# GpSimd taken out of the last two attention blocks and given the ternary weights; the short last FFN tile packed to a whole one

## The diff under test

Three things change. In the last two blocks `share` is 0: VectorE subtracts all 1024 columns of a step, and TensorE's first half waits for VectorE. The nine passes over the weights (`ternary`) move from VectorE, where they stood between the token tiles of the projection stage, to GpSimd, which begins the bias additions and then these passes when its part of the third block from the end is done. In the FFN the sixth tile of each group holds the last 64 columns of w1 and of w2 side by side as one tile of 128, made by one set of matmuls; in `down` the upper and lower parts of these 64 hidden columns lie on the two halves of the partitions, against a copy of the 64 rows of w3 on either half.

```diff
 POOLW = (448, 448)
-LASTW = 512
 FCH = [(i * P, min(P, FF - i * P)) for i in range((FF + P - 1) // P)]
+HALF = FF % P
+LASTF = len(FCH) - 1
 OC = NH * DV // P
...
         WT = sb("WT", [P, 2 * DC * FF + len(FCH) * D], fp16)
-        W1Q = WT[:, 0:DC * FF].rearrange("p (c n) -> p c n", c=DC)
-        W2Q = WT[:, DC * FF:2 * DC * FF].rearrange("p (c n) -> p c n", c=DC)
+        W12 = WT[:, 0:2 * DC * FF].rearrange("p (c n) -> p c n", c=DC)
+        W1Q, W2Q = W12[:, :, 0:FF], W12[:, :, FF:2 * FF]
         W3Q = WT[:, 2 * DC * FF:].rearrange("p (c n) -> p c n", c=len(FCH))
...
             "wq_in", "k_tab_in", "q_tab_in", "id_in", "bo_in", "wo_in"))
+        rw_dup = sem("rw_dup")
         rw_in = [sem(f"rw_in{i}") for i in range(3)]
...
             "k_in", "k_ones", "amax_d", "aall_p", "vscale", "v_hi", "vp_ready"))
-        (wabs, wsum, wgam, w_tern) = map(sem, ("wabs", "wsum", "wgam", "w_tern"))
+        (wabs, wsum, wgam, tern_p, w_tern) = map(sem, ("wabs", "wsum", "wgam", "tern_p", "w_tern"))
...
+        def hidden(f):
+
+            return slice(HALF, P) if f == LASTF else slice(0, P)
+
         def kv_of(b):
...
-            return POOLW[(t + 1) % 2 if t else 1] if t < STEPS * (NB - 2) else LASTW
+            return POOLW[(t + 1) % 2 if t else 1] if t < STEPS * (NB - 2) else 0
...
                 later_loads(b - 1)
+
+            sp.wait_ge(wabs, 3)
+            sp.dma_start(RW3[HALF:P, (FF // P) * D:], w3t[(FF // P) * P:, :]).then_inc(rw_dup, 16)
...
                 pool_block(b)
-            pool_block(NB - 2)
-
-            pool_block(NB - 1)
...
                 nc.gpsimd.tensor_tensor(XS[:, n, :], XS[:, n, :], BO[:, :], ALU.add).then_inc(bo_p, 1)
+
+            def ternary(i, raw, q):
+
+                nc.gpsimd.tensor_scalar(raw, raw, WS[:, 12 + i:13 + i], -1.0, ALU.mult, ALU.max).then_inc(tern_p, 1)
+                pool.wait_ge(tern_p, 2 * i + 1)
+                nc.gpsimd.tensor_scalar(raw, raw, 1.0, 12582912.0, ALU.min, ALU.add).then_inc(tern_p, 1)
+                pool.wait_ge(tern_p, 2 * i + 2)
+                nc.gpsimd.tensor_scalar(q, raw.rearrange("p (c n) -> p c n", c=q.shape[1]), -12582912.0, None,
+                                        ALU.add).then_inc(w_tern, 1)
+
+            pool.wait_ge(wgam, 1)
+            ternary(0, RW1, W1Q)
+            ternary(1, RW2, W2Q)
+            pool.wait_ge(rw_dup, 16)
+            ternary(2, RW3, W3Q)
...
-            w_abs = (W1Q, W2Q, W3Q)
+            w_abs = (WT[:, 0:DC * FF], WT[:, DC * FF:2 * DC * FF], WT[:, 2 * DC * FF:])
...
                     act.wait_ge(rw_zero, 1)
-                nc.scalar.activation(w_abs[m].rearrange("p c n -> p (c n)").bitcast(bf16), (RW1, RW2, RW3)[m],
+                nc.scalar.activation(w_abs[m].bitcast(bf16), (RW1, RW2, RW3)[m],
                                      ACT.Abs, accum_out=WS[:, m:m + 1]).then_inc(wabs, 1)
...
                     act.wait_ge(o_ready, 4 * (j - 1))
-                rows = FCH[f][1]
-                nc.scalar.copy(HP[0:rows, j % 2, 0, f, :], HD[0:rows, i % 4, :]).then_inc(hh_a, 1)
+                nc.scalar.copy(HP[hidden(f), j % 2, 0, f, :], HD[hidden(f), i % 4, :]).then_inc(hh_a, 1)
...
                 if i < NG:
-                    rows = FCH[i % len(FCH)][1]
+                    f = i % len(FCH)
                     act.wait_ge(g_ready, i + 1)
...
                         act.wait_ge(hid_d, i - 1)
-                    nc.scalar.activation(SG[0:rows, i % 2, :], PS[0:rows, 2 * (i % 3), :],
+                    nc.scalar.activation(SG[hidden(f), i % 2, :], PS[0:FCH[f][1], 2 * (i % 3), :],
                                          ACT.Sigmoid).then_inc(sig_a, 1)
...
                                         ALU.subtract).then_inc(ct_d, 1)
-
-            def ternary(i, k):
-                raw, q = ((RW1, W1Q), (RW2, W2Q), (RW3, W3Q))[i]
-                if k == 0:
-                    need(step(nc.vector.tensor_scalar(raw, raw, WS[:, 12 + i:13 + i], -1.0, ALU.mult, ALU.max)))
-                elif k == 1:
-                    need(step(nc.vector.tensor_scalar(raw, raw, 1.0, 12582912.0, ALU.min, ALU.add)))
-                else:
-                    nc.vector.tensor_scalar(q.rearrange("p c n -> p (c n)"), raw, -12582912.0, None,
-                                            ALU.add).then_inc(w_tern, 1)
...
             normalise(NB - 1)
-            TERNARY = dict(zip((1, 2, 4, 5, 6, 8, 9, 10, 12), itertools.product(range(3), range(3))))
             for n in range(NT):
...
                     norm_low(n // 4 - 1)
-                if n in TERNARY:
-                    ternary(*TERNARY[n])
...
                 j, f = divmod(i, len(FCH))
-                rows = FCH[f][1]
                 dve.wait_ge(hh_a, i + 1)
-                nc.vector.tensor_tensor(HP[0:rows, j % 2, 1, f, :], HD[0:rows, i % 4, :], HP[0:rows, j % 2, 0, f, :],
+                low = HP[0:HALF, j % 2, 0, f, :] if f == LASTF else HP[:, j % 2, 1, f, :]
+                nc.vector.tensor_tensor(low, HD[hidden(f), i % 4, :], HP[hidden(f), j % 2, 0, f, :],
                                         ALU.subtract).then_inc(hl_d, 1)
...
                     norm_low(NC - 1)
-                rows = FCH[i % len(FCH)][1]
+                f = i % len(FCH)
                 dve.wait_ge(sig_a, i + 1)
...
                     dve.wait_ge(hl_d, i - 3)
-                nc.vector.tensor_tensor(HD[0:rows, i % 4, :], SG[0:rows, i % 2, :], PS[0:rows, 2 * (i % 3) + 1, :],
+                gate = PS[hidden(f), 2 * (i % 3) + (0 if f == LASTF else 1), :]
+                nc.vector.tensor_tensor(HD[hidden(f), i % 4, :], SG[hidden(f), i % 2, :], gate,
                                         ALU.mult).then_inc(hid_d, 1)
...
-                pe.wait_ge(r_pool, STEPS * b + s + 1)
+                if share(STEPS * b + s):
+                    pe.wait_ge(r_pool, STEPS * b + s + 1)
+                else:
+                    pe.wait_ge(r_dve, STEPS * b + s + 1)
                 product(b, s, 0)
...
                 j, f = divmod(i, len(FCH))
-                h0, rows = FCH[f]
+                h0 = FCH[f][0]
                 tok = slice(j * 512, (j + 1) * 512)
...
                     pe.wait_ge(hid_d, i - 2)
-                for w, wq in enumerate((W1Q, W2Q)):
+                for w in range(1 if f == LASTF else 2):
+                    at = h0 if w == 0 else FF + HALF + h0
                     for c in range(DC):
                         for k, part in enumerate((T2H, T2L)):
-                            last = nc.tensor.matmul(PS[0:rows, 2 * (i % 3) + w, :], wq[:, c, h0:h0 + rows],
+                            last = nc.tensor.matmul(PS[:, 2 * (i % 3) + w, :], W12[:, c, at:at + P],
                                                     part[:, c, tok], start=(c == 0 and k == 0),
...
                         pe.wait_ge(o_sb, n - 1)
-                    for f, (_, rows) in enumerate(FCH):
-                        for k in range(2):
-                            last = nc.tensor.matmul(PS[:, 6 + n % 2, 0:D], HP[0:rows, j % 2, k, f, i * P:(i + 1) * P],
-                                                    W3Q[0:rows, f, :], start=(f == 0 and k == 0),
-                                                    stop=(f == len(FCH) - 1 and k == 1))
+                    for f in range(len(FCH)):
+                        for k in range(1 if f == LASTF else 2):
+                            last = nc.tensor.matmul(PS[:, 6 + n % 2, 0:D], HP[:, j % 2, k, f, i * P:(i + 1) * P],
+                                                    W3Q[:, f, :], start=(f == 0 and k == 0), stop=f == LASTF)
                     last.then_inc(o_ready, 1)
...
         "w1t": np.ascontiguousarray(arr("ffn_w1").T),
-        "w2t": np.ascontiguousarray(arr("ffn_w2").T),
+        "w2t": np.ascontiguousarray(np.roll(arr("ffn_w2").T, FF % P, axis=1)),
         "w3t": np.ascontiguousarray(arr("ffn_w3").T),
```

## The computation

```python
def _quantize(w):
    gamma = jnp.mean(jnp.abs(w))
    return jnp.clip(jnp.round(w / (gamma + EPS)), -1.0, 1.0)
def _bitlinear(x, w):
    return jnp.matmul(x, _quantize(w).T)
...
scores = jnp.einsum('bkgqd,bkld->bkgql', qg, k) / D_K ** 0.5
probs = jax.nn.softmax(scores, axis=-1)
ctx = jnp.einsum('bkgql,bkle->bkgqe', probs, v)
...
x = x + attention(_layernorm(x)) @ W_out + b_out          # x: 1 x 2048 x 256
x1 = _bitlinear(_layernorm(x), w1)                        # w1, w2: 704 x 256
x2 = _bitlinear(_layernorm(x), w2)
hidden = jax.nn.sigmoid(x1) * x2
x = x + _bitlinear(hidden, w3)                            # w3: 256 x 704
```

## The kernel as it stood

| what | us |
| --- | --- |
| time, median of 3 runs (1161.04 to 1162.31) | 1161.5 |
| the profiled execution's own time | 1160.7 |
| its span on the core | 1158.9 |
| attention's last value product ends, projection stage begins | at 1019.0 |
| first matmul of the FFN's `up` | at 1087.8 |

### One profiled run, no edit

The page is one execution under the profiler, slowest core; times in us unless marked ns, Lnnn a source line. Parts: engine busy times, 40 slices in busy tenths (PEclk is TensorE's granted clock), DMA queues, the critical chain, the costliest instruction groups (busy, mean ns, idle before and its releaser), DMA issues.

```text
span 1158.9 us, 29895 instructions
## 1 busy us (share of the span) xinstructions
PE 1107.0 (96%) x11322; PEld 779.2 (67%) x11322; DVE 1021.0 (88%) x2291; ACT 899.5 (78%) x1239; POOL 535.0 (46%) x566
## 2 busy tenths in 40 slices
PE   4869999999999999999999999999999999788998
PEld 2427777777777777777777777777777776577654
DVE  5778999999999999999999999999999998868864
ACT  5478888888888888888888888888888889632442
POOL 3645555555555555555555555555555554540000
PEclk9979999999999999999999999999999999999999
DMA  6341111233310000000000000000000000000001
GB/s 188 107 116 34 27 34 33 36 38 39 69 53 27 2 2 2 2 2 16 2 2 2 2 2 2 1 3 2 2 1 2 2 2 2 2 1 1 1 23 51
DMA packets 24052, 27.15 MB, mean 23 GB/s; under 512 B 6628, under 2 KB 21156, under 8 KB 23588
## 3 DMA queue, kind: packets, MB, share of 16 engines
q1 hardware_dynamic: 23908, 25.24, 9.2%
HBM read 18.22 MB, written 6.82 MB: 22 GB/s over the span
## 4 chain that ended last, share of the span: by engine, by line
PE 87%; DVE 5%; ACT 4%; issue 2%; POOL 1%; DMA 0%; DVEq 0%; ACTq 0%; POOLq 0%
PE PS L1083 39%; PE PS L1074 18%; PE PS L1050 10%; PE PS L1060 10%; PE PS L1252 4%; PE PS L1214 2%; PE PS L1265 2%; PE PS L1203 1%; DVE KA L774 1%; DVE PR L822 1%; ACT PF L478 1%; ACT PF L565 1%; POOL PR L434 1%; PE PS L1023 0%; DVE AB L730 0%
## 5 line engine op out<-in xcount | busy, mean ns | idle before, releaser
L434 POOL TENSOR_TENSOR PR<-PF 128x448 f16<-128x448 f32 (+1 forms) x512 | 482.6, 943 | 456.4 <-DVE PR L822 456.4
L1083 PE MATMUL PS<-VP,PF 128*128 128x129 f16 x4096 | 559.6, 220 | 5.5 <-POOL PR L434 5.4
L1083 PE MATMUL PS<-VP,PR 128*128 128x129 f16 x4096 | 556.9, 219 | 0.0
L565 ACT ACTIVATE PF<-PS 128x1024 f32<-128x1024 f32 x512 | 523.9, 1024 | 6.3 <-PE PS L1074 6.2
L822 DVE TENSOR_TENSOR PR<-PF 128x576 f16<-128x576 f32 (+1 forms) x512 | 446.0, 871 | 48.2 <-ACT PF L565 46.3
L1083 PEld LDWEIGHTS PS<-VP,PR 128*128 128x128 f16 x4096 | 399.9, 98 | 101.3 <-issue 0.3
L1083 PEld LDWEIGHTS PS<-VP,PF 128*128 128x128 bf16 x4096 | 400.3, 98 | 54.2 <-POOL PR L434 9.6
L541 ACT ACTIVATE AB<-PS 128x512 f32<-128x512 f32 x512 | 306.7, 599 | 98.4 <-DVE MX L730 68.5
L730 DVE CUSTOM_DVE_ANT_0 AB<-PS,AB 128x512 f32<-128x512 f32 x512 | 348.2, 681 | 22.1 <-PE PS L1060 18.6
L1074 PE MATMUL PS<-QC,KA 99*128 99x512 bf16 x1024 | 306.1, 380 | 4.3 <-ACT PF L565 3.3
L1050 PE MATMUL PS<-KB,QC 96*128 96x512 bf16 x256 | 99.5, 389 | 10.1 <-DMA KB<-uv_parts 3.9
(11 more groups left out here) (122 smaller groups left out, 732.9 us busy)
## 6 DMA issues: line engine op xcount, KB each, us to landing
QC<-MPT SPq DMA_DIRECT2D x252, 0.8 KB
q_parts<-PT SPq DMA_DIRECT2D x8, 384.0 KB, 3.4
QC<-q_parts SPq DMA_DIRECT2D x24, 128.0 KB, 4.7
XS<-x_dram SPq DMA_DIRECT2D x4, 512.0 KB, 6.2
out_dram<-XS SPq DMA_DIRECT2D x16, 128.0 KB, 1.7
QC<-q_parts SPq DMA_DIRECT2D x48, 32.0 KB, 1.9
QC<-q_parts SPq DMA_DIRECT2D x24, 64.0 KB, 2.8
KA<-k_parts SPq DMA_DIRECT2D x6, 192.0 KB, 4.0
```

The costliest lines, as they stand in the source:

```text
L434: nc.gpsimd.tensor_tensor(PR[:, s % 4, 0:width], PF[:, s % 4, 0:width], PHI[:, s % 4, 0:width], ALU.subtract).then_inc(r_pool, 1)
L565: nc.scalar.activation(PF[:, s % 4, :].rearrange("p (k n) -> p k n", k=2), SCO[:, 2 * (s % 2):2 * (s % 2) + 2, :], ACT.Exp).then_inc(e_don ...
L1083: last = nc.tensor.matmul(ACC[:, i, :], p[:, s % 4, col:col + P], VP[:, 2 * s + k, kv_of(b), 0:ACCW], start=(s == 0 and k == 0 and i % 2 = ...
```

## On the chip

Change in run time: +0.9%.

The changed kernel takes 1172.4 us (median; 1171.2 to 1173.1) against 1161.55 us for the kernel before: a ratio of 1.009, 95% interval 1.0077 to 1.0102. It is 10.8 us slower. The span of the profiled execution grew from 1158.9 to 1169.4 us.

What follows compares the result with a forecast made beforehand. The prediction took VectorE, held up by GpSimd, to bound the last two blocks and TensorE the FFN. From 1161.5 us it took 7.4 saved behind attention and added 14 for the waits: 1168 us, range 1152 to 1177.

Steps and rivals of the forecast that it cites:

- forecast of "slower": Whole kernel: slower than before by over 0.2%, chance 0.58; within 0.2% 0.06, faster 0.36.
- What sets the pace in the last two blocks: Last two attention blocks: VectorE sets the pace, 16 subtractions of 1024 columns at about 1.22 us, 19.5 us, plus about 11.
- about a wash: Last two attention blocks: VectorE alone would end attention about where it ends now, since GpSimd's 1.04 us behind each step goes.
- The exclusion: Last two blocks: VectorE and GpSimd exclude each other when both read SBUF operands; 0.69 us operation took 1.44 us beside GpSimd.
- the doubt that passes with one tensor input might not hold VectorE up: Last two blocks: single-input passes don't exclude VectorE, only savings count, about 1154 us; no separate chance, faster overall 0.36.
- The size, the step that missed: Last two blocks: passes 1.5 to 2.3 us each; waits 6 us for additions, 13 for passes, less 5; 14 us added.
- The number of turns: Last two blocks: in strict turns VectorE waits out most of GpSimd's 16 additions and nine passes.
- The saving in the FFN: FFN, TensorE chain without a gap: four matmuls of 48 fewer per `up` and `down` group, 5.6 us saved in all.
- The saving in the projection stage: Projection stage: one VectorE weight pass stood on the chain with 0.94 us; with the others gone, 1.8 us saved.

## Review

### Why the forecast of "slower" held, and which terms were off

The main cause of the 10.8 us is GpSimd's ternary weight passes: each is one instruction of 3.8 to 5.5 us on SBUF data, and VectorE's next subtraction or other operation with two SBUF inputs waits out most of what is left of it. With the nine passes back on VectorE and all else of the change kept, the kernel took 1157.05 us instead of 1172.4; with the same passes left on GpSimd but cut into four instructions each, 1157.1.

- **What sets the pace in the last two blocks.** The forecast said VectorE, with 1.22 us for a subtraction of 1024 columns when alone. Right: with GpSimd silent (its additions and passes held back until attention had ended) it took 1.229 us (mean of 16). The forecast that this part is about a wash also held: from the first subtraction of the two blocks to the end of attention it took 32.6 us with GpSimd silent, in two runs, and 33.5 us with the work shared as before. The kernel with VectorE alone there and the joined tile took 1154.5 us, the one with only the joined tile 1156.1, with overlapping intervals.

- **The exclusion.** The forecast read from one pair of rows of the kernel before that VectorE and GpSimd exclude each other, by a 0.69 us subtraction that took 1.44 us and ended just after GpSimd's. The changed kernel shows the same with instructions about five times as long, and the doubt that passes with one tensor input might not hold VectorE up did not come true. Beside the passes, five VectorE operations took longer than with GpSimd silent: three subtractions (3.29, 4.98 and 4.98 us instead of 1.22), the low part of the output weights (4.98 instead of 1.28) and a sum of the context (3.33 instead of 0.42), 16.2 us together. With 0.8 us for a slower last product, see the clock below, this is the 17.0 us by which the passes lengthened the stage (51.9 us, against 35.0 with the passes on VectorE). From 1012 to 1035 us VectorE was on the chain almost alone. This trace and the run with GpSimd's work held back until attention had ended agree with the Trainium skill, "SBUF — State Buffer", section "Who interferes with whom", that a VectorE instruction with two SBUF inputs contends with a GpSimd instruction that reads SBUF: a 1024-column operation with one input in PSUM kept 1.21 us beside the passes, and batch-norm statistics of one SBUF input kept 0.43 us. Its further statement there, that `tensor_scalar` in a two-port mode contends too, would account for the normalisations that took 3.9 instead of 0.41 us; that they ran in such a mode is not shown here.

- **The size, the step that missed.** The forecast added 14 us for the stage; it was 18.0. Within it a pass was put at 1.5 to 2.3 us, scaled from a two-input subtraction. Undisturbed passes took 5.0 us (scale and maximum), 5.0 us (minimum and add) and 3.8 us (add alone) for 1408 columns: about two to three times as much. The number of turns was overestimated, which hid most of this: nine passes were to be waited out before attention ended, and in fact five had ended by then, the sixth having begun 2 us before. That the sum came near is thus in part luck, two errors that went against each other. The additions were put at 6 us and the passes at 13 us, less 5 for both; in the stage the additions cost 2.4 us and the passes 17.0, less the 0.9 us that VectorE alone gains. Not every operation is held up: the third pass started at 1018.08 us, and a subtraction that VectorE had begun at 1018.01 took its free 1.2 us. Between two passes VectorE so gets a second turn, at its free length.

- **The saving in the FFN.** Forecast 5.6 us, by counting 4 matmuls of 48 away in every group. By the traces 6.6 us, all of it from the joined tile: that alone gave 5.1 us on the kernel's time (1161.2 to 1156.1; 3.8 to 7.5 by the 95% interval) and an FFN of 64.5 us by its trace. More than the count went away: 48 matmuls of the last `down` took 6.16 us before (0.128 each), 44 took 4.99 us after (0.113 each), and `up` went from 10.59/48 = 0.221 to 8.65/40 = 0.216 us each. TensorE's busy time in the FFN fell by 8.7 us, from 67.5 to 58.8, of which 2.1 us came back as more idle time: in the changed kernel it waits longer for VectorE in `down` (3.1 against 1.1 us).

```profile
1150.19 6.16 PE PS L1265 x48
...
1161.81 4.99 PE PS L1277 x44
```

The first line is of the kernel before, the second of the changed one.

- **The saving in the projection stage.** Forecast 1.8 us for the passes leaving VectorE. The stage shrank by 0.9 us in the changed kernel, where whole passes ran on until 1054 us and it began at the lower clock, and by 1.8 us with each pass cut into four (67.0 against 68.8 us).

- **The clock, which the forecast did not have.** In the changed kernel TensorE was busy 1.78 of 5 us from 995 to 1000 and 1.68 of 5 from 1025 to 1030, and its granted clock stood at 0.53 from 1000 to 1005 us and at 0.50 from 1020 to 1037, the lower of its two levels. Where TensorE was on the chain in that state it was slow: the last product of attention took 1.92 us against 1.08 with GpSimd silent, the eight transposes behind it, which open the projection stage, 1.72 against 0.89. These two are 1.7 us. Most of the fall goes with VectorE's waits on the passes: over the stage the clock was 0.76 in the changed kernel and 0.91 with the passes cut. Part of it comes without GpSimd: with GpSimd silent it was 0.66 from 1000 to 1005 us, after TensorE had been busy 2.42 of the 5 us before, and in the kernel before 1.00.

```profile
1000.00:1005.00 5.00, 3.44 (x47) 2.54 (x44) 2.37 (x8) 2.94 (x3) 2.93 (x3) 1.00 0.01 3
...
1000.00:1005.00 5.00, 4.88 (x48) 4.32 (x49) 4.86 (x13) 1.32 (x2) 0.00 (x0) 0.66 0.01 3
```

The first line is of the kernel before, the second of the one with GpSimd's work held back. How much of the time around 1000 us is the clock's was not isolated.

- **Why the loss does not depend on attention.** When the same GpSimd work was held back until attention had ended, attention finished at 1020.0 us but the kernel took 1174.5 us: the stage up to the FFN grew from 68.8 to 89.9 us. The passes then met the small serial operations of the second layer norm: four-column operations of 0.17 us took 2.5, 2.65 and 4.0 us, and three normalisations 14.4 us instead of 1.06.

By the kernels' times the parts come to: joined tile -5.1 us, VectorE alone in the last two blocks with late additions -1.6 us (1156.1 to 1154.5, within the spread), additions early +2.6 us, passes on GpSimd +15.3 us. Each is the difference between one kernel and the next, up to the changed one, so that they add up to the change is no further proof.

### What to carry to other kernels

An engine that is idle is not free to use: before moving elementwise work to GpSimd, look in the trace for VectorE operations with two SBUF inputs, and for `tensor_scalar` from SBUF, that would run beside it, and count each as held up for most of the rest of the GpSimd instruction. What then matters is the length of one GpSimd instruction, not the total: cut it to about the length of VectorE's own operations, or keep it away from stretches in which VectorE is on the chain, short serial operations above all. Joining two half-filled tiles into one whole tile paid more than its matmul count, because the changes between whole and half tiles went away too.

### What the runs showed of the hardware that was not expected

- GpSimd's passes over 1408 float32 columns with one tensor input took 4.96 to 5.03 us with two arithmetic steps and 3.77 us with one, when nothing was seen to hold them (3.5 and 2.7 ns a column), against 0.86 to 0.95 us on VectorE. The Trainium skill, "GPSIMD Engine Reference", section "4.1 Engine selection", has one-input elementwise work at roughly line rate; here GpSimd took 4.4 to 5.8 times as long as VectorE, and the measurement decides.
- The smallest operations are held up like large ones. Timeline of VectorE in the run with GpSimd's work held back until after attention:

```profile
1040.96 2.64 DVE L682 TENSOR_TENSOR RS<-RS 128x4 f32<-128x4 f32 x1
1043.64 0.16 DVE L683 TENSOR_TENSOR RS<-RS 128x4 f32<-128x4 f32 x1
1043.83 0.44 DVE L684 TENSOR_SCALAR RS<-RS 128x4 f32<-128x4 f32 x1
1044.31 3.99 DVE L685 TENSOR_TENSOR RS<-RS 128x4 f32<-128x4 f32 x1
```

Four columns cost 0.16 us or 3.99 us. GpSimd's passes in that stretch were recorded from 1040.47 to 1044.25 and from 1044.24 to 1049.27 us: the operation of 0.16 us ran in the last 0.6 us of the first, just behind one that had waited. Taking their free time off, operations with two SBUF inputs were let through 0.8 to 1.2 us before the recorded end of the pass.
- By the starts of the matmuls, the change between whole and half ones costs time, not the half ones. In the kernel before, consecutive matmuls of `down` start 0.109 us apart when both are whole; the first with 64 rows after a whole one starts 0.205 us after it, the next 0.12, and the first whole one after these 0.20. In `up` matmuls with 64 columns start 0.216 us apart, like whole ones, and 0.31 us lie on either side of the eight of them. 39 such changes of about 0.095 us each come to an estimated 3.7 us for the FFN, and the changed kernel has none of them.
